# Routed experts: up-projections from rounded splits, made two tiles in front

**Trace summary.** One profiled execution on the slowest core, in us unless ns is written; L12 is line 12 of the kernel. 1 busy time (PEld: TensorE's weight loads), 2 busy tenths in 40 slices (PEclk: granted clock), 3 DMA queues, 4 the chain that ended last, 5 costly groups with the idle time before them and its releaser, 6 DMA issues.

```text
span 1368.3 us, 21718 instructions
## 1 busy us (share of the span) xinstructions
PE 1259.9 (92%) x7106; PEld 925.3 (68%) x7106; DVE 583.2 (43%) x1475; ACT 581.2 (42%) x1180; POOL 495.3 (36%) x414
## 2 busy tenths in 40 slices
PE   5989997799998999999899999999999999999980
PEld 5977886455654688888787888886555555555550
DVE  3573553455655466577727322222222222222224
ACT  0115553455564455544543322223444444444433
POOL 1343443767562244323024576000333333333330
PEclk9999998899999999999999999999999999999995
DMA  9390000000000200000000544504222222222226
GB/s 314 133 270 18 1 1 0 0 1 1 0 0 1 86 0 0 1 1 1 2 1 12 201 160 156 150 25 168 42 41 41 40 41 42 41 42 42 41 24 187
DMA packets 55759, 79.66 MB, mean 58 GB/s; under 512 B 5472, under 2 KB 49792, under 8 KB 52480
## 3 DMA queue, kind: packets, MB, share of 16 engines
q1 hardware_dynamic: 38528, 56.58, 13.3%
q0 software_dynamic: 14624, 14.36, 7.0%
q10 hardware_dynamic: 2528, 7.62, 1.7%
HBM read 50.03 MB, written 28.51 MB: 57 GB/s over the span
## 4 chain that ended last, share of the span: by engine, by line
PE 67%; issue 5%; DVE 4%; ACT 3%; DMA 1%; POOL 1%; ACTq 0%; SPq 0%; POOLq 0%; DVEq 0%
PE PS L1065 10%; PE PS L1122 10%; PE PS L1144 9%; PE PS L1130 6%; PE PS L1076 6%; PE PS L713 4%; PE PS L793 3%; PE PS L1137 3%; PE PS L725 2%; PE PS L766 2%; PE PS L728 2%; PE PS L834 2%; PE PS L815 2%; PE PS L802 1%; PE PS L776 1%
## 5 line engine op out<-in xcount | busy, mean ns | idle before, releaser
L2203 POOL DMA_INDIRECT acc_rows<-mem x79 | 123.0, 1557 | 360.8 <-DVE mem L1978 188.7
L1969 DVE TENSOR_TENSOR mem<-mem,PS 128x512 f32<-128x512 f32 x79 | 54.3, 688 | 286.3 <-ACT mem L1477 286.3
L1122 PE MATMUL PS<-mem 128*128 x316 | 161.8, 593 | 0.9 <-ACT mem L1467 0.9
L1065 PE MATMUL PS<-rows_split,shared_split 128*128 128x512 f32 x640 | 162.2, 402 | 0.0
L1144 PEld LDWEIGHTS PS<-mem 128*128 128x128 f32 x632 | 100.5, 189 | 60.1 <-issue 60.1
L1065 PEld LDWEIGHTS PS<-rows_split,shared_split 128*128 128x128 f32 x640 | 118.4, 188 | 21.5
L713 PE MATMUL PS<-x_split,ff_split 128*128 128x512 f32 x480 | 129.3, 401 | 2.1 <-issue 2.1
L1607 DVE TENSOR_TENSOR ff_inner<-mem,ff_inner 128x512 fp32r<-128x512 f32 x96 | 78.9, 822 | 109.1 <-ACT ff_inner L1241 108.9
L1144 PE MATMUL PS<-mem 128*128 x632 | 123.8, 339 | 0.8 <-ACT mem L1472 0.8
L1472 ACT COPY mem<-PS 128x512 f32<-128x512 f32 x79 | 46.2, 585 | 169.6 <-PE PS L1137 169.6
L713 PEld LDWEIGHTS PS<-x_split,ff_split 128*128 128x128 f32 x480 | 91.1, 190 | 24.8 <-issue 3.2
(11 more groups left out here) (294 smaller groups left out, 2216.8 us busy)
## 6 DMA issues: line engine op xcount, KB each, us to landing
mem<-in_experts SPq DMA_DIRECT2D x12, 1152.0 KB, 9.9
mem<-in_patches SPq DMA_DIRECT2D x8, 1536.0 KB, 7.4
sorted_rows<-mem SPq DMA_DIRECT2D x1, 7742.0 KB, 33.1
mem<-sorted_rows SPq DMA_DIRECT2D x79, 98.0 KB, 1.9
mem<-in_experts ACTq DMA_DIRECT2D x4, 1152.0 KB, 9.4
acc_rows<-mem SPq DMA_DIRECT2D x8, 384.0 KB, 3.2
mem<-acc_rows SPq DMA_DIRECT2D x8, 384.0 KB, 6.9
out_dram<-mem SPq DMA_DIRECT2D x8, 384.0 KB, 2.6
```

The lines of the kernel that those rows point to most:

```text
L1065: mm = pe.matmul(PS[:, 2 + 2 * (m % 2) + g, :], shs[:, w, g, P * m:P * m + P], sx[:, b, x, :], start=i == 0, stop=i == 4)
L1122: pe.matmul(PS[:, 2 * g + b, :], exT[:, b, 0, :], mem[:, bass.ds(w + MI * g, MI)], start=True, stop=False)
L2203: pool.indirect_dma_start(ACC, bass.IndirectOffsetOnAxis(ap=tokidx[:, b:b + 1], axis=0), ey[:, b, :], None, compute_op=ALU.add).then_inc(e ...
```

**Old kernel.**

| what | us |
|---|---|
| time, median of 3 runs | 1366.3 |
| the profiled execution's own time | 1370.06 |
| its span in the trace | 1368.3 |
| TensorE busy | 1259.9 (92% of the span) |
| VectorE busy | 583.2 (43%) |
| ScalarE busy | 581.2 (42%) |
| GpSimd busy | 495.3 (36%) |

**Task.**

```python
scores = softmax(xf @ gate_w.T)                     # xf: (4096, 192)
topw, topi = top_k(scores, 2)
comb = zeros((T, 16)).at[arange(T)[:, None], topi].set(topw)
h = silu(einsum('td,eid->tei', xf, w1)) * einsum('td,eid->tei', xf, w3)
y = einsum('tei,edi->td', h * comb[:, :, None], w2)
z = silu(xf @ sw1.T) * (xf @ sw3.T) @ sw2.T         # shared expert, SI = 1024
return y + z                                        # then a residual and a layer norm
```

**Modification.** The rows and the up weights of an expert tile are each split into a rounded high part and the rest, both of type fp32r. ScalarE writes the high part of all 3 x 512 columns of a tile's weights (`ex_split_high`, in place of the copy of 512 columns) and of the turned rows; VectorE writes what is left (`ex_split_low`, `ex_low_rows`). The weights are split for tile j + 2 in the step of tile j. An up-projection becomes high x high + low x high + high x low: three products of main rows for each of the two, and three pairs of tails. The first tile is turned into another PSUM bank in front of the last shared product, and its splits are made before the last sum of the shared stage. The loads of the last four experts go from ScalarE's queue to the sync queue and wait for the last shared product instead of the last shared sum; the last store of `acc_rows` goes to ScalarE's queue. TensorE no longer waits for those loads: ScalarE's split does.

```diff
-            def ex_main(j, b, g, w):
+            def ex_main(j, b, g):
+                cols = slice(MI * g, MI * g + MI)
                 if g == 0:
                     pe.wait_ge(e_xt.sem, e_xt.done(j))
+                    pe.wait_ge(e_w.sem, e_w.done(j))
+                    pe.wait_ge(e_xl.sem, e_xl.done(j))
                     pe.wait_ge(e_silu.sem, e_silu.recycled(j))
                 else:
                     pe.wait_ge(e_g.sem, e_g.recycled(j))
-                pe.matmul(PS[:, 2 * g + b, :], exT[:, b, 0, :], mem[:, bass.ds(w + MI * g, MI)],
-                          start=True, stop=False)
+                pe.matmul(PS[:, 2 * g + b, :], ex_high[:, b, 0, :], ew[b][:, 0, cols], start=True, stop=False)
+                pe.matmul(PS[:, 2 * g + b, :], ex_low[:, b, 0, :], ew[b][:, 0, cols], start=False, stop=False)
+                if g == 0:
+                    pe.wait_ge(e_wl.sem, e_wl.done(j))
+                pe.matmul(PS[:, 2 * g + b, :], ex_high[:, b, 0, :], ew[b][:, 1, cols], start=False, stop=False)
 
             def ex_rest(j, b):
-                pe.wait_ge(e_w.sem, e_w.done(j))
-                for g in range(2):
-                    tail = slice(DT * g, DT * g + DT)
-                    pe.matmul(PS[:, 2 * g + b, :], exT[tail, b, 1, :], ew[tail, b, :],
-                              start=False, stop=True).then_inc((e_h1, e_h3)[g].sem, 1)
+                for s, x in ((0, ex_low), (1, ex_high), (0, ex_high)):
+                    for g in range(2):
+                        tail = slice(DT * g, DT * g + DT)
+                        mm = pe.matmul(PS[:, 2 * g + b, :], x[tail, b, 1, :], ew[b][tail, s, 2 * MI:3 * MI],
+                                       start=False, stop=s == 0 and x is ex_high)
+                        if s == 0 and x is ex_high:
+                            mm.then_inc((e_h1, e_h3)[g].sem, 1)
...
+            def ex_split_high(j, b, met=None):                      # ScalarE
+                w = weights_at(act, j, met)
+                act.wait_ge(e_h3.sem, e_h3.recycled(j))
+                act.copy(ew[b][:, 0, :], mem[:, bass.ds(w, 3 * MI)]).then_inc(e_w.sem, 1)
...
-            def ex_step_act(j, b, met=None, first=False, final=False):
+            def ex_step_act(j, b, met=None, first=False, ahead=2):
                 if not first:
                     ex_hidden_turned(j - 1, 1 - b)
-                if not final:
+                if ahead:
                     ex_turned(j + 1, 1 - b)
-                    ex_tails(j + 1, 1 - b, met)
                 ex_silu(j, b)
+                if ahead == 2:
+                    ex_split_high(j + 2, b, met)
...
+            def ex_split_low(j, b):                                 # VectorE
+                w = weights_at(dve, j)
+                dve.wait_ge(e_w.sem, e_w.done(j))
+                dve.tensor_tensor(ew[b][:, 1, :], mem[:, bass.ds(w, 3 * MI)], plain(ew[b][:, 0, :]), ALU.subtract)\
+                    .then_inc(e_wl.sem, 1)
+
+            def ex_low_rows(j, b):
+                bank = ex_turn_bank(j)
+                dve.wait_ge(e_xt.sem, e_xt.done(j))
+                dve.tensor_tensor(ex_low[:, b, 0, :], PS[:, bank, 0:P], plain(ex_high[:, b, 0, :]), ALU.subtract)
+                for a in (slice(0, DT), slice(DT, P)):
+                    ins = dve.tensor_tensor(ex_low[a, b, 1, :], PS[0:DT, bank, P:2 * P], plain(ex_high[a, b, 1, :]),
+                                            ALU.subtract)
+                ins.then_inc(e_xl.sem, 1)
...
+            def ex_step_dve(j, b, first=False, ahead=2):
+                if ahead:
+                    ex_low_rows(j + 1, 1 - b)
+                ex_hidden(j, b)
+                if not first:
+                    ex_rows(j - 1, 1 - b)
+                if ahead == 2:
+                    ex_split_low(j + 2, b)
...
+                if t == last:                                       # sync queue
+                    sp.wait_ge(s_dn.sem, s_dn.done(SC * NT - 1))
+                    for e in range(NE - LATE, NE):
+                        sp.dma_start(mem[:, e * EW:(e + 1) * EW], d["experts"][e]).then_inc(lastw_in, 16)
+                    break
...
             act.wait_ge(s_z.sem, s_z.done(last))
-            for e in range(NE - LATE, NE):
-                act.dma_start(mem[:, e * EW:(e + 1) * EW], d["experts"][e]).then_inc(lastw_in, 16)
+            act.dma_start(ACC[last * TT:TOK, :].rearrange("(j p) n -> p j n", p=P), zo).then_inc(s_acc, 16)
```

More of the change, by code:

```diff
@@ L325, in build @@
         up3 = work(TT)
-        exT = Region(work.at - TT, work.at)(2 * 2 * P, b=2, k=2)
+        ex_high = Region(work.at - TT, CONSTS).rounded("ex_x_high", 2 * 2 * P, b=2, k=2)
         work = Region(H2, SHWORK)
-        esil = work(2 * MI, b=2)
-        eg = work(2 * MI, b=2)
+        xg = work(AHEAD * ROW, b=AHEAD)
+        ew = [work.rounded("ex_weights0", 2 * 3 * MI, s=2)]
+        esil, eg = work(2 * MI, b=2), work(2 * MI, b=2)
+        work = Region(SHWORK, SHWORK + 6 * TT + BPT * D + 4 * TT)
+        ew.append(work.rounded("ex_weights1", 2 * 3 * MI, s=2))
+        assert work.at == SHWORK + 6 * TT
+        ex_low = work.rounded("ex_x_low", 2 * 2 * P, b=2, k=2)
+        work.at = SHWORK + 6 * TT + BPT * D
+        egT = work(2 * MI, b=2)
         ey = work(2 * D, b=2)
         egate = work(2)
[L333 to L336, removed]
         work = Region(0, SHW)
@@ L434, in build @@
         e_tr, e_xt, e_h1, e_h3 = signal("ex_turned", 1), signal("ex_x", 1), signal("ex_h1", 2), signal("ex_h3", 2)
-        e_silu, e_g, e_w = signal("ex_silu", 2), signal("ex_hidden", 2), signal("ex_tails", 2)
+        e_silu, e_g = signal("ex_silu", 2), signal("ex_hidden", 2)
+        e_w, e_wl, e_xl = signal("ex_weights_high", 2), signal("ex_weights_low", 2), signal("ex_x_low", 1)
         e_ht, e_htc = signal("ex_hidden_turned", 2), signal("ex_hidden_copied", 1)
@@ L551, in sh_low, with ex_turn_bank @@
                 .then_inc(s_xt.sem, 1)
-        HEAD = 4
+        HEAD, EX_FIRST = 4, 0
+        def ex_turn_bank(j):
+            return 0 if j is EX_FIRST else 4
         def weights_at(engine, j, met=None):
@@ L615, in _ @@
                     sp.dma_start(mem[:, e * EW:(e + 1) * EW], d["experts"][e]).then_inc(experts_in, 16)
-            assert few * NT >= NE - LATE
+            assert few * last >= NE - LATE
             def rows_in(j, b):
@@ L1079, in sh_down, with ex_turn @@
                 mm.then_inc(s_dn.sem, 1)
+            def ex_turn(j):
+                bank = ex_turn_bank(j)
+                pe.wait_ge(e_in[j % AHEAD], 16 * (j // AHEAD + 1))
+                pe.wait_ge(e_xl.sem, e_xl.recycled(j))
+                pe.transpose(PS[:, bank, 0:P], xg[:, j % AHEAD, 0:DM], ident)
+                pe.transpose(PS[0:DT, bank, P:2 * P], xg[:, j % AHEAD, DM:D], ident).then_inc(e_tr.sem, 1)
             def sh_tile(t, b, more):
@@ L1100, in sh_tile @@
                         sh_turn(t + 1, 1 - b)
+                if t == last:
+                    pe.wait_ge(s_xt.sem, s_xt.done(last))
+                    ex_turn(EX_FIRST)
                 sh_down(t, SC - 1)
@@ L1146, in ex_down @@
                 mm.then_inc(e_y.sem, 1)
-            ex_turn(0)
             pe.wait_ge(experts_in, 16 * (NE - LATE))
-            w_before, w = None, weights_at(pe, 0, met_pe)
+            w_before, w = None, weights_at(pe, 0)
             for j in range(ET):
                 b = j % 2
-                ex_main(j, b, 0, w)
+                ex_main(j, b, 0)
                 if j:
@@ L1157, in _ @@
                     ex_turn(j + 1)
-                ex_main(j, b, 1, w)
+                ex_main(j, b, 1)
                 ex_rest(j, b)
-                if j == HEAD - 1:
-                    pe.wait_ge(lastw_in, 16 + 16 * LATE)
-                w_next = weights_at(pe, j + 1, met_pe if j + 1 < HEAD else None) if j < ET - 1 else None
+                w_next = weights_at(pe, j + 1) if j < ET - 1 else None
                 if j == 1:
@@ L1419, in _, with ex_turned @@
                     sh_rows(0)
+            def ex_split_high(j, b, met=None):
+                w = weights_at(act, j, met)
+                act.wait_ge(e_h3.sem, e_h3.recycled(j))
+                act.copy(ew[b][:, 0, :], mem[:, bass.ds(w, 3 * MI)]).then_inc(e_w.sem, 1)
+            def ex_turned(j, b):
+                bank = ex_turn_bank(j)
+                act.wait_ge(e_tr.sem, e_tr.done(j))
+                act.wait_ge(e_h3.sem, e_h3.recycled(j))
+                act.copy(ex_high[:, b, 0, :], PS[:, bank, 0:P])
+                act.copy(ex_high[0:DT, b, 1, :], PS[0:DT, bank, P:2 * P])
+                act.copy(ex_high[DT:P, b, 1, :], PS[0:DT, bank, P:2 * P]).then_inc(e_xt.sem, 1)
             def sh_tile_act(t, b, more):
@@ L1453, in _ @@
                 sh_tile_act(t, t % 2, t < last)
[L1456 to L1467, removed]
             def ex_hidden_turned(j, b):
@@ L1477, in ex_silu @@
                 act.activation(esil[:, b, :], PS[:, b, :], ACT.Silu).then_inc(e_silu.sem, 1)
```

(45 more changed lines are left out.)

**Effect.** Faster: a run takes 1.3% less time than it did.

The kernel after takes 1349.4 us (median of 4 runs, 1347.5 to 1354.6) against 1366.6 us (median of 4 runs) of the kernel before: a ratio of 0.9874, 95% interval 0.9848 to 0.9900, some 17 us less. The forecast was 1351 us, 1338 to 1365.

The account below looks back on a forecast made before the run. GpSimd's serial adds into acc_rows were to set the pace: from 951 us, 78 intervals of 4.65 us end near 1314, against near 1330 before, some 15 us less. Forecast 1351 us, range 1338 to 1365.

Parts of the forecast that it names:

- the two sums: Expert stage, work per tile after the change: ScalarE about 3.4 us, VectorE about 4.0 us, both hidden under TensorE's 4.2 us.
- The way to slower: Expert stage: VectorE's long subtraction delays GpSimd's descriptors or its waits add up; 5.1 us a tile, about 1380 us; chance 0.14.

**Why the prediction was right.**

**What sets the pace.** The kernel became 17 us faster because TensorE's tile of 128 rows became shorter, and no more than that because GpSimd starts each add into the accumulator only when the one before has landed, every 4.64 us. The forecast named this limit, at 4.65 us. It is the main cause of the measured time, and it is shown: with adds of 64 rows in place of 128 the changed kernel took 1330.5 us in place of 1349.4, while the same cut left the kernel before at 1366.9; and with a third of the new products and VectorE's longest instruction left out, but whole adds, it took 1348.7. With both cuts at once a single run took 1310.4. The change cut TensorE's tile from 4.93 to 4.45 us; 0.29 of that 0.48 is collected, and the rest waits for adds.

The Trainium skill, "DMA: Bandwidth & Descriptors", Anatomy of one DMA, says that the fixed cost of a DMA issued by GpSimd is dominated by the wait for its completion and not by its set-up. The runs agree that most of an add does not go with its size: halving the rows took the landing only from 3.5 to 3.1 us. How the rest divides they do not show; GpSimd itself is busy with an add for 1.55 us of the 3.5. The Trainium skill, same page, Rules for kernel authors, says that an accumulating DMA must wait for an earlier one on the same bytes; no run here let two adds overlap.

**The sum.** Forecast were a first add near 951 us, 78 intervals of 4.65 us and a last add near 1314, some 15 us less than before. Measured were 953.4 us, 4.64 us and 1315.6. Two ends were off and partly cancelled: the first add came 2.3 us later, and the last add of the kernel before starts at 1334.0 us, not near 1330, so the adds end 18.4 us earlier. That the forecast time came within 2 us is in part this luck. What the forecast said of the first add, that the last store of the shared sums holds it, is what the profile names (it waits 102.25 us, until a DMA into the accumulator). Its 2.3 us are no effect to build on: in the three experiments on the changed kernel it started between 948.5 and 951.7 us.

**TensorE's tile was mis-sized, without consequence.** The forecast let two main products go from 1.9 to 1.5 us and the tails from 1.13 to 0.76, and the tile to 4.2 to 4.4. One tile of the kernel before, from main product to main product, tails and the next down products (timeline of TensorE):

```profile
1155.73 1.02 PE L1122 MATMUL PS<-mem 128*128 x2
...
1156.58 0.60 PE L1137 MATMUL PS<-mem 128*128 128x128 f32 x4
...
1157.24 1.02 PE L1122 MATMUL PS<-mem 128*128 x2
...
1158.19 1.13 PE L1130 MATMUL PS<-mem 64*128 64x512 f32 x4
...
1159.25 1.57 PE L1144 MATMUL PS<-mem 128*128 x8
```

From start to start the two main products took 0.85 and 0.95 us there, and the tails 1.06. In the changed kernel with adds of 64 rows, where TensorE waits for nothing, they take 0.84, 0.87 and 0.90 us: 0.09 us less for the main products and 0.16 for the tails, where the forecast had 0.4 and 0.37. Rounded products do follow one another every 0.23 us, but the first of a group takes 0.3 to 0.4. The pairs of tails on the two halves of the rows did stay side by side: six at 0.23 us one after the other would be 1.4 us, not 0.90. The other 0.23 of the 0.48 us came from shorter gaps around the other products of the tile, which the forecast had not counted. Had the adds not been in the way, its 4.2 to 4.4 us would have promised too much.

The Trainium skill, "FP8 and Floating Point Precision", TensorE Precision Notes, says that true fp32 takes four passes through the array. The kernel before agrees: a float32 product of 512 columns stands for 0.86 us in its chain of waits, 3.7 times the 0.23 us of a rounded one. Three rounded products therefore save at most a fifth, 0.86 - 3 x 0.23 = 0.17 us, and the starts of the groups took part of that back.

**VectorE and ScalarE.** Forecast were 1.75 and 1.47 us for the splits of one expert and about 4.0 and 3.4 us a tile; measured were 1.758 and 1.476 us, and with adds of 64 rows 205.8 and 182.1 us of 250 for 56 tiles, 3.7 and 3.3 us. Both hid, as forecast. The rows named for the two sums hold only the splits. What the engines did already stands in their busy times before, 77.5 and 147.4 us for some 62 tiles; for the low parts of the turned rows, about 1.0 us of the 4.0, no row was named, and they took some 0.8 us a tile (0.28 and 0.57).

**The way to slower did not come about.** VectorE's long subtraction was to hold up GpSimd's descriptors. An add occupies GpSimd for 1.572 us in the mean after, 1.557 before, and one single add of 2.7 us accounts for nearly all of the difference. Nor did VectorE's own waits add up to 5.1 us a tile: the stage ran at 4.64, and with adds of 64 rows at 4.42.

**What to carry to other kernels.**

Before an engine at 100% is made faster, look for a serial chain beside it and read its own interval where it has work waiting, such as while it catches up after a late start: that interval is the next limit, and a gain is collected only down to it. When a busy share close to one and the profile's named releaser point to an engine, cut that engine's work and see whether the time moves; here a third of the new products went and nothing moved. The next gain in this kernel lies in the adds, not in the products.

**What the runs showed that was not expected.**

The adds have slow ones: intervals over 5.1 us, 9 in the trace before, where 4.93 is usual, and 4 after, where 4.4 to 4.8 is usual. With adds of 64 rows on the kernel after there were 15, and nearly to the end every fourth add took 4.8 to 5.7 us to the next, where 4.2 is usual; one of them took 4.66 us to land in place of 3.1.

The packet records of the traces show what most of them have in common. In the run with adds of 64 rows on the kernel after, each of the 15 had a packet of 16 KB of the queue that the profile calls "instruction" in flight among its own packets, and these took 1.4 to 1.9 us from first to last, where 0.74 is the median. So it was with 8 of the 9 slow adds before, but with only 1 of the 4 after. (Packets are given to adds by their order. In that run the first packet of every add is stamped 12.6 to 12.8 us after the add's start, so the two clocks are read as a constant apart.) No run moved these loads: that they delay the adds is likely and not shown, and what the other slow adds wait for stays open.
